# Row scores and row maxima two batches ahead of the column scores in a two-layer cross-attention kernel

## The chip, the cores and the metric

One core of one Trainium2 chip runs the whole program. The metric is the device time of one execution, in microseconds (us). A time is the median of several runs. Each profile page is one profiled execution.

## The reference

Sixteen batches of 112 tokens with 256 features pass four stages, each added to its input: cross-attention over 375 context rows, a mixture-of-experts network, a second cross-attention, and a feed-forward network whose operands are quantised to four-bit floats. The change concerns the two attention stages alone:

```python
q = (query @ Wq.T + bq).reshape(B, N, HEADS, HEAD_DIM)     # B 16, N 112, 16 heads of 16
k = (key @ Wk.T + bk).reshape(B, M, HEADS, HEAD_DIM)       # M 375
v = (value @ Wv.T + bv).reshape(B, M, HEADS, HEAD_DIM)
attn = softmax(einsum('bnhd,bmhd->bnmh', q, k) / 4, over m)   # layer 1: times -1/4
out = einsum('bnmh,bmhd->bnhd', attn, v).reshape(B, N, C) @ Wo.T + bo
```

## The kernel before

Layer 0 attention, the experts, layer 1 attention and the feed-forward network run one after the other. Each attention layer first projects keys and queries of all batches, splits them in two half-precision parts and stores them in DRAM (`kscr`, `qscr`). Then comes the part that is changed, one **body** per batch, b = 0 to 15, with a start-up pass (b = -1) ahead of them.

For every batch the scores are computed twice. TensorE computes them once with the query tokens on the partitions (**row scores**, `score_rows`, step `R`, eight pairs of heads, two matmuls each). VectorE takes the maximum over the context of each pair (`row_maximum`, L1226), splits the 16 maxima of a token in two half-precision parts (`split_maxima`, L1232 and L1233), TensorE turns them (`turn_maxima`, step `M`, L709), VectorE copies them (`copy_maxima`, L1241, into `mT`), and SyncE's queue writes them by two DMAs into rows 96 and 97 of the queries' tile (`flatten`, L380, `Qz<-mT`). Only then can the same scores be computed with the context on the partitions (**column scores**, `score_cols`, step `C`, L665, 12 units): the two extra rows subtract the maximum inside the matmul. ScalarE takes the exponentials (L999), TensorE multiplies by the values (step `A`, L679), and the tail of a batch (`S` turn sums, `T` turn values, `O` project out, L728) is done one body later.

The keys and queries of a batch come back from DRAM by `load_kq`: nine DMAs of SyncE's queue, three for keys (L367, `Kp<-kscr`) and six for queries (L372, `Qz<-qscr`), into one of `NR = 4` slots. `keys_here(b)` makes TensorE wait until all nine have landed. The first two batches are loaded by `load_first(0)` and `load_first(1)` between the last stores of the split parts; then SyncE waits until all stores have landed, and goes on with:

```python
load_kq(2)
flatten(0)
for b in range(B - 1):
    ...                      # wait for the values of batch b; context of batch b + 2
    load_kq(b + 3)           # b > 0: after the column scores of the bodies before b
    flatten(b + 1)
```

A queue is served in order, so whatever stands behind a waiting entry waits as well. This holds for each engine: the order of steps is written out by hand in `PE_FIRST`, `PE_ORDER`, `DVE_ORDER` and `ACT_ORDER`. In body b TensorE takes the row scores and the values (`V`, `W`) of batch b + 1 between the column scores of batch b. `score_rows` also waits until the maxima two pairs back have been taken (two pairs of PSUM banks), and for pair 1 until the maxima of the batch before were copied. In layer 1 VectorE quantises the weights of the last stage between its maxima, nine pieces per body.

Of the kernel before, what the change touches and what calls it, by code (L numbers as in the profile page):

```python
# [12 lines left out]
B, S, D = 16, 112, 256  # L13
M = 375
KC = 125
NJ = M // KC
H, HD = 16, 16
C2 = D // 128
PAIRS = H // 2
GT, GI = 4, 4  # L20
# [10 lines left out]

PE_FIRST = "R R V V R V V R W R W R R R M"
PE_ORDER = "R R V C C V R C V C R V C R S C R C W C W R C R C T A A C C M O A A"
DVE_ORDER = "max max max max max max normalise max max split copy residual"
ACT_ORDER = "exp exp exp exp values exp exp exp exp last exp exp turned exp exp sums"
# [58 lines left out]
def build(nc, x, ctxT, attn, wc, ebias, powers, wgu, wdn, fg, fu, fd, out):  # L96
    ctx = ExitStack()
    with ctx:
        def sb(name, shape, dt=F32):
            return ctx.enter_context(nc.sbuf_tensor(name, shape, dt))  # L100
# [45 lines left out]
        W = sb("W", [128, B * ET])  # L146
# [161 lines left out]
        def _(sp):  # L308
# [48 lines left out]
            for l in (0, 1):  # L357
                def load_values_ctx(b, par):
                    sp.dma_start(ctx_sb[par][:, :, :],
                                 ctxT[b].rearrange("(c p) m -> p c m", p=128)).then_inc(values_ctx_loaded[par], 16)  # L360
# [14 lines left out]
                def flatten(b):  # L375

                    sp.wait_ge(maxima_copied, B * l + b + 1)
                    q0 = b % NR * PAIRS * 2 * S
                    for part in (0, 1):
                        sp.dma_start(Qz[96 + part:97 + part, q0:q0 + PAIRS * 2 * S].rearrange("o (h q) -> o h q", q=S),  # L380
                                     mT[H * part:H * part + H, :]).then_inc(maxima_flattened, 16)
# [38 lines left out]

                load_kq(2)
                flatten(0)
                for b in range(B - 1):
                    if b + 2 < B:
                        sp.wait_ge(values_projected, 2 * (B * l + b + 1))
                        load_values_ctx(b + 2, b % 2)
                    if b + 3 < B:
                        if b > 0:
                            sp.wait_ge(col_scores_ready, NJ * GT * (B * l + b))
                        load_kq(b + 3)  # L430
                    flatten(b + 1)
                if l == 0:

                    def load_gate_up(e, par):
# [140 lines left out]
        def _(pe):  # L575
# [17 lines left out]
            for l in (0, 1):  # L593
                g0 = B * l
# [28 lines left out]
                with pe.Fori(0, B // 2 - 1) as i:  # L623
                    for k in (1, 2):
                        g = i * 2 + (g0 + k)
# [17 lines left out]
                def score_rows(g, p):  # L643

                    if g * PAIRS + p >= 2:
                        pe.wait_ge(row_maximum_taken, g * PAIRS + p - 1)
                    if p == 1 and g > 0:
                        pe.wait_ge(maxima_copied, g)
                    k0, q0 = (g % NR * PAIRS + p) * M, (g % NR * PAIRS + p) * 2 * S
                    for u in (0, 1):  # L650
                        last = mm(ps[0:S, 2 * (p % 2) + u, 0:M], Qz[0:96, q0 + u * S:q0 + (u + 1) * S],  # L651
                                  Kp[0:96, k0:k0 + M], start=True, stop=True)
                    last.then_inc(row_scores_ready, 1)
# [30 lines left out]
                def turn_sums(g):  # L684

                    pe.wait_ge(sums_copied, g + 1)
                    for t in range(GT):
                        last = nc.tensor.transpose(ps[0:S, 6, 128 * t:128 * t + 128], Ot[:, t, :], ident[:, :])
                    last.then_inc(sums_turned, 1)
# [17 lines left out]
                def turn_maxima(g):  # L707
                    pe.wait_ge(maxima_split, g + 1)
                    nc.tensor.transpose(ps[0:2 * H, 3, 400:400 + S // 2].bitcast(F16), mm16[0:S, :],  # L709
                                        ident16[0:S, 0:S]).then_inc(maxima_turned, 1)  # L710
# [20 lines left out]
                def keys_here(b):  # L731
                    pe.wait_ge(kq_loaded[b % NR], 9 * 16 * (B // NR * l + b // NR + 1))

                keys_here(0)
                for b in range(-1, B):
                    g = g0 + b
                    if 0 <= b < B - 1:
                        keys_here(b + 1)
                    rows, cols, sums = iter(range(PAIRS)), iter(range(NJ * GT)), iter(range(GT))
                    values = iter([(j, c) for j in range(NJ) for c in range(C2)])  # L740
                    for step in (PE_FIRST if b < 0 else PE_ORDER).split():
                        if step == "R" and b < B - 1:
                            score_rows(g + 1, next(rows))
                        elif step in ("V", "W") and b < B - 1:
                            project_values(g + 1, *next(values))
                            if step == "W":
                                values_begun = g + 2
                        elif step == "M" and b < B - 1:
                            turn_maxima(g + 1)
                        elif step == "C":  # L750
                            score_cols(g, next(cols))
                        elif step == "A":
                            sum_values(g, next(sums))
                        elif step == "S" and b > 0:
                            turn_sums(g - 1)
                        elif step == "T" and b > 0:
                            turn_values(g - 1)
                        elif step == "O" and b > 0:
                            project_out(g - 1)
                            outs_begun = g  # L760
# [102 lines left out]
            for k, (w, pieces) in enumerate(TURNS):  # L863
                if k >= 2:
                    pe.wait_ge(weights_copied, k - 1)
                for a, c, col in pieces:
                    if w < 2:
                        src, r, n = fq[0:FCH[a], (6 * w + a) * D + 128 * c:(6 * w + a) * D + 128 * c + 128], 128, FCH[a]
                    else:
                        at = 12 * D + a * FI + 128 * c  # L870
                        src, r, n = fq[:, at:at + FCH[c]], FCH[c], 128
# [246 lines left out]
        def _(dve):  # L1118
            V = nc.vector
# [63 lines left out]
            for l in (0, 1):  # L1183
                g0 = B * l
# [23 lines left out]
                with dve.Fori(0, B // 2 - 2) as i:  # L1208
                    for par in (0, 1):
                        g = i * 2 + (g0 + par)  # L1210
# [12 lines left out]
                def row_maximum(g, p):  # L1223

                    dve.wait_ge(row_scores_ready, g * PAIRS + p + 1)
                    V.tensor_reduce(ext[0:S, 2 * p:2 * p + 2], ps[0:S, 2 * (p % 2):2 * (p % 2) + 2, 0:M],  # L1226
                                    AX_X, red).then_inc(row_maximum_taken, 1)

                def split_maxima(g):

                    dve.wait_ge(row_maximum_taken, (g + 1) * PAIRS)
                    ch.link(V.tensor_scalar(mm16[0:S, 0:H], ext[0:S, :], -1.0, None, ALU.mult))  # L1232
                    V.scalar_tensor_tensor(mm16[0:S, H:2 * H], ext[0:S, :], -1.0, mm16[0:S, 0:H],  # L1233
                                           ALU.mult, ALU.subtract).then_inc(maxima_split, 1)

                def copy_maxima(g):

                    dve.wait_ge(maxima_turned, g + 1)
                    if g > 0:
                        dve.wait_ge(maxima_flattened, 32 * g)  # L1240
                    V.tensor_copy(mT[0:2 * H, :], ps[0:2 * H, 3, 400:400 + S // 2].bitcast(F16)).then_inc(maxima_copied, 1)  # L1241
# [17 lines left out]
                if l == 1:  # L1259
                    dve.wait_ge(ffn_weights_loaded, 16 * 5)  # L1260
                    dve.wait_ge(padding_set, 7)
                for p in range(PAIRS):
                    row_maximum(g0, p)
                split_maxima(g0)
                copy_maxima(g0)
                for b in range(B):
                    g, pairs, pieces = g0 + b, iter(range(PAIRS)), iter(range(9))
                    for step in DVE_ORDER.split():
                        if step == "max" and b < B - 1:
                            row_maximum(g + 1, next(pairs))  # L1270
                        elif step == "split" and b < B - 1:
                            split_maxima(g + 1)
                        elif step == "copy" and b < B - 1:
                            copy_maxima(g + 1)
                        elif step == "normalise" and b > 0:
                            normalise(g - 1)
                        elif step == "residual" and b > 0:
                            residual(g - 1, b - 1)
                        if l == 1 and step == "max":
                            quantise_weights(b, next(pieces))  # L1280
                    if l == 1:
                        quantise_weights(b, next(pieces))
# [4 lines left out]
                if l == 0:  # L1287
# [25 lines left out]
                    src, step = eq, 1  # L1313
                    while step < ET:
# [3 lines left out]
                        src, step = dst, 2 * step  # L1318
# [182 lines left out]
```

## Time and profile before

| | |
|---|---|
| median of 3 runs | 1109.3 us (1109.05 to 1110.9) |
| profiled execution, its own time | 1109.39 us |
| its span, first to last instruction | 1107.6 us, mean TensorE clock 0.958 of full |
| attention bodies of layer 0 | from about 90 to 310 us of the span |
| attention bodies of layer 1 | from about 705 to 933 us of the span |
| TensorE, VectorE, ScalarE busy over the span | 944.3, 696.9, 413.0 us |
| DMA traffic | 86.58 MB, nearly all by SyncE's queue |

Starts are counted from the first instruction. PE is TensorE, DVE is VectorE, ACT is ScalarE, SPq is SyncE's queue. A matmul row merges neighbours of one line; the bracket behind it is the idle time of the engine ahead of it and what ended that.

### The profile page before, as it was taken

The numbers are of one execution on the slowest core, as the hardware profiler recorded it, in microseconds if no ns is written. First come the engines' busy times: TensorE is split into PE (matmuls) and PEld (weight loads), VectorE is DVE, ScalarE is ACT, GpSimd is POOL, SyncE is SP. The second block draws the span as 40 slices with busy tenths as digits, with TensorE's granted clock in tenths as the row PEclk, the third lists the DMA queues.
The fourth block names the chain that finished last, engine by engine and source line by source line (L and its number), as shares of the span: only waits on it lengthen the run. The fifth ranks groups of instructions, "written<-read, shape, count | busy, mean of one in ns | idle before, by whom it ended". The sixth has DMA issues, their size and how long they took to land.

```text
span 1107.6 us, 24599 instructions
## 1 busy us (share of the span) xinstructions
PE 944.3 (85%) x7382; PEld 704.3 (64%) x7382; DVE 696.9 (63%) x1520; ACT 413.0 (37%) x966; POOL 136.5 (12%) x129
## 2 busy tenths in 40 slices
PE   3995999999988778989888866599999997798887
PEld 1663778788764365757766646377777775465555
DVE  4444677777548414343444455478888885799995
ACT  1341666666644430101101103256666665211111
POOL 7021000000012310000000000300000000344442
PEclk9997999999968999999999997799999999899999
DMA  9788444453115620201002121645354400000000
GB/s 272 195 231 178 91 94 84 85 104 78 58 42 139 190 72 24 62 24 47 28 24 76 38 82 42 136 82 100 85 99 88 90 16 3 0 12 12 12 12 17
DMA packets 129452, 86.58 MB, mean 78 GB/s; under 512 B 52195, under 2 KB 129123, under 8 KB 129379
## 3 DMA queue, kind: packets, MB, share of 16 engines
q1 hardware_dynamic: 129378, 85.58, 33.0%
q8 instruction: 49, 0.80, 0.3%
q14 instruction: 25, 0.20, 0.1%
HBM read 67.52 MB, written 17.79 MB: 77 GB/s over the span
## 4 chain that ended last, share of the span: by engine, by line
issue 36%; DVE 27%; PE 21%; DMA 6%; DVEq 4%; SPq 2%; POOL 2%; ACT 1%; POOLq 0%; ACTq 0%
PE ps L827 8%; DVE ext L1226 8%; PE ps L843 3%; DMA qscr<-qsp 2%; DVE Pr L1174 2%; DVE X L1375 2%; PE ps L589 2%; DMA Qz<-mT 2%; DVE Pr L1179 2%; DVE Pr L1177 2%; DVE amh L1406 1%; DVE Pr L1428 1%; PE ps L679 1%; POOL ksp L520 1%; PE ps L614 1%
## 5 line engine op out<-in xcount | busy, mean ns | idle before, releaser
L1226 DVE TENSOR_REDUCE ext<-ps 112x2 f32<-112x750 f32 x256 | 235.5, 933 | 57.7 <-PE ps L651 55.5
L999 ACT ACTIVATE Pr<-ps 125x448 f32<-125x448 f32 x384 | 199.1, 543 | 98.5 <-PE ps L665 85.0
L827 PE MATMUL ps<-xT,wgu 128*128 128x224 f32 x672 | 143.2, 364 | 16.6 <-issue 9.2
L827 PEld LDWEIGHTS ps<-xT,wgu 128*128 128x128 f32 x672 | 122.9, 191 | 38.8 <-issue 36.9
L665 PE MATMUL ps<-Qz,Kp 98*125 98x224 f16 x768 | 131.0, 266 | 16.2 <-DMA Qz<-mT 13.8
L651 PE MATMUL ps<-Kp,Qz 96*112 96x375 f16 x512 | 124.1, 334 | 13.4 <-DMA Qz<-qscr 12.2
L665 PEld LDWEIGHTS ps<-Qz,Kp 98*125 98x125 f16 x768 | 94.7, 137 | 49.9 <-DMA Qz<-mT 19.1
L719 PE MATMUL ps<-wv,ctx 128*125 128x256 f32 x384 | 121.2, 400 | 0.5 <-ACT Vx L1005 0.5
L589 PE MATMUL ps<-ctx,wk 128*128 128x375 f32 x256 | 95.9, 523 | 28.4 <-DMA bqk<-bqk 15.1
L1071 ACT ACTIVATE Pr<-ps 128x224 f32 x84 | 30.0, 357 | 227.3 <-PE ps L827 226.7
L1359 DVE TENSOR_TENSOR Pr<-Pr,ps (+1 forms) x84 | 32.6, 388 | 125.3 <-ACT Pr L1071 124.2
L843 PE MATMUL ps<-wdn,Pr 128*112 128x256 f32 x336 | 90.3, 393 | 22.0 <-DVE X L1375 17.0
L1375 DVE SCALAR_TENSOR_TENSOR X<-ps,W,X 112x256 f32<-112x256 f32 x168 | 73.6, 479 | 49.4 <-PE ps L843 21.0
L886 PE MATMUL ps<-Pr 128*112 128x352 f32 x256 | 85.5, 479 | 16.9 <-DVE Pr L1428 16.4
L589 PEld LDWEIGHTS ps<-ctx,wk 128*128 128x128 f32 x256 | 50.5, 207 | 64.3 <-DMA bqk<-bqk 15.1
L843 PEld LDWEIGHTS ps<-wdn,Pr 128*112 128x112 f32 x336 | 54.2, 176 | 51.5 <-issue 43.9
L679 PE MATMUL ps<-Pr,Vx 125*32 125x112 f32 x3072 | 86.9, 261 | 0.0
L651 PEld LDWEIGHTS ps<-Kp,Qz 96*112 96x112 f16 x512 | 61.3, 133 | 31.6 <-issue 19.0
L679 PEld LDWEIGHTS ps<-Pr,Vx 125*32 125x32 f32 x3072 | 71.4, 110 | 14.9 <-ACT Pr L999 5.5
L886 PEld LDWEIGHTS ps<-Pr 128*112 128x112 f32 x256 | 44.5, 183 | 47.8 <-DVE Pr L1428 20.3
L719 PEld LDWEIGHTS ps<-wv,ctx 128*125 128x125 f32 x384 | 64.0, 197 | 4.8 <-ACT Vx L1005 1.4
L512 POOL TENSOR_TENSOR X<-X,bo 112x256 f32 x32 | 22.5, 724 | 350.8 <-DVE xn L1148 350.3
(140 smaller groups left out, 1088.3 us busy)
## 6 DMA issues: line engine op xcount, KB each, us to landing
ctx<-ctxT SPq DMA_DIRECT2D x64, 375.0 KB, 3.8
Kp<-kscr SPq DMA_DIRECT2D x96, 187.5 KB, 4.2
kscr<-ksp SPq DMA_DIRECT2D x32, 375.0 KB, 4.3
wgu<-wgu SPq DMA_DIRECT2D x32, 256.0 KB, 2.7
Qz<-qscr SPq DMA_DIRECT2D x192, 28.0 KB, 4.0
wdn<-wdn SPq DMA_DIRECT2D x32, 128.0 KB, 2.0
qscr<-qsp SPq DMA_DIRECT2D x32, 112.0 KB, 4.0
X<-x_in SPq DMA_DIRECT2D x1, 1792.0 KB, 12.5
```

Source lines behind the costliest of these rows:

```text
L589: last = mm(ps[:, 4 * l + 2 * par + m, 0:M], wk[l][:, c, 128 * m:128 * m + 128], ctx_sb[par][:, c, :], start=(c == 0), stop=(c == C2 - 1))
L651: last = mm(ps[0:S, 2 * (p % 2) + u, 0:M], Qz[0:96, q0 + u * S:q0 + (u + 1) * S], Kp[0:96, k0:k0 + M], start=True, stop=True)
L665: last = mm(ps[0:KC, 4 + k % 2, u * 2 * S:(u + 1) * 2 * S], Kp[0:98, k0:k0 + KC], Qz[0:98, q0:q0 + 2 * S], start=True, stop=True)
L679: last = mm(ps[32 * q:32 * q + 32, 6, t * S:(t + 1) * S], Vx[g % 2][0:KC, j, h, :], Pr[g % 2][0:KC, j, h, :], start=(j == 0), stop=(j == N ...
L719: last = mm(ps[0:KC, 7, (j % 2) * D:(j % 2 + 1) * D], ctx_sb[g % 2][:, c, j * KC:(j + 1) * KC], wv[l][:, c, :], start=(c == 0), stop=(c == ...
L827: last = mm(ps[:, bass.ds((n & 1) + bank, 1), 0:CT], wgu_sb[par][:, q, EI * half_:EI * half_ + EI], xT2[:, q, c * CT:(c + 1) * CT], start= ...
L843: last = mm(ps[0:S, bass.ds((n & 1) * 2 + (4 + v // 2), 1), (v % 2) * D:(v % 2 + 1) * D], hE[par][c][:, v * S:(v + 1) * S], wdn_sb[par][:, ...
L886: last = mm(ps[0:S, bank + half_, 0:FI // 2], xqT[:, c, :], w[:, c, half_ * (FI // 2):(half_ + 1) * (FI // 2)], start=(c == 0), stop=(c == ...
L999: A(Pr[g % 2][0:KC, j, GI * t:GI * t + GI, :].rearrange("r h q -> r (h q)"), ps[0:KC, 4 + k % 2, 0:GI * S], ACT.Exp, scale=scale).then_inc ...
L1226: V.tensor_reduce(ext[0:S, 2 * p:2 * p + 2], ps[0:S, 2 * (p % 2):2 * (p % 2) + 2, 0:M], AX_X, red).then_inc(row_maximum_taken, 1)
L1359: V.tensor_tensor(h, h, ps[:, bass.ds((n & 1) + 2, 1), 0:CT].rearrange("p o q -> p (o q)"), ALU.mult).then_inc(expert_gated, 1)
L1375: last = V.scalar_tensor_tensor(xb, y.rearrange("q o d -> q (o d)"), W[0:S, bass.ds(e + b * ET, 1)], xb, ALU.mult, ALU.add)
```

## The change

`AHEAD = 2`: the row scores, row maxima and the flattening of a batch are done two bodies ahead of its column scores and not one. The values stay one body ahead. The start-up pass therefore handles the rows of batches 0 and 1, and bodies 14 and 15 have no rows, no maxima and no `M`. The waits for keys and queries move with them.

```diff
-PE_FIRST = "R R V V R V V R W R W R R R M"
+AHEAD = 2
+PE_FIRST = "R R V V R V V R W R W R R R M R R R R R R R R M"
...
                 load_kq(2)
                 flatten(0)
+                flatten(1)
                 for b in range(B - 1):
...
                         load_kq(b + 3)
-                    flatten(b + 1)
+                    if b + AHEAD < B:
+                        flatten(b + AHEAD)
...
-                keys_here(0)
                 for b in range(-1, B):
                     g = g0 + b
-                    if 0 <= b < B - 1:
-                        keys_here(b + 1)
-                    rows, cols, sums = iter(range(PAIRS)), iter(range(NJ * GT)), iter(range(GT))
+                    if b < 0:
+                        keys_here(0)
+                        keys_here(1)
+                    elif b < B - AHEAD:
+                        keys_here(b + AHEAD)
...
-                        if step == "R" and b < B - 1:
-                            score_rows(g + 1, next(rows))
+                        if step == "R" and b < B - AHEAD:
+                            score_rows(*next(scored))
...
-                        elif step == "M" and b < B - 1:
-                            turn_maxima(g + 1)
+                        elif step == "M" and b < B - AHEAD:
+                            turn_maxima(next(turned))
...
-                for p in range(PAIRS):
-                    row_maximum(g0, p)
-                split_maxima(g0)
-                copy_maxima(g0)
+                for n in range(AHEAD):
+                    for p in range(PAIRS):
+                        row_maximum(g0 + n, p)
+                    split_maxima(g0 + n)
+                    copy_maxima(g0 + n)
...
-                        if step == "max" and b < B - 1:
-                            row_maximum(g + 1, next(pairs))
+                        if step == "max" and b < B - AHEAD:
+                            row_maximum(g + AHEAD, next(pairs))
```

`split_maxima` and `copy_maxima` of VectorE's loop are shifted by `AHEAD` in the same way.

## Rows read from the trace of the kernel before

**Rows 1.** The page: the span.

```profile
span 1107.6 us, 24599 instructions
```

**Rows 2.** Waits from 83 to 312 us (layer 0): total, times, longest.

```profile
PE ps L665 <- DMA Qz<-mT: 7.9, 5, 5.1
```

**Rows 3.** Waits from 700 to 935 us (layer 1).

```profile
PE ps L709 <- DVE mm L1233: 8.9, 16, 1.6
...
PE ps L665 <- DMA Qz<-mT: 5.9, 6, 1.8
```

**Rows 4.** Order of time, start of layer 0: start, us, engine, what.

```profile
90.50 1.48 PE L651 MATMUL ps<-Kp,Qz 96*112 96x375 f16 x4 [5.24 <-DMA Qz<-qscr]
...
92.84 1.90 SPq L372 DMA_DIRECT2D Qz<-qscr  x2
...
97.84 3.48 DVE L1226 TENSOR_REDUCE ext<-ps 112x2 f32<-112x750 f32 x4 [0.28 <-PE ps L651]
...
101.78 0.22 PE L709 MATMUL ps<-ident,mm 112*32 112x112 f16 x1 [1.58 <-DVE mm L1233]
...
105.51 1.23 SPq L380 DMA_DIRECT2D Qz<-mT  x2
...
108.47 1.01 PE L665 MATMUL ps<-Qz,Kp 98*125 98x224 f16 x4 [5.14 <-DMA Qz<-mT]
...
120.52 0.85 PE L651 MATMUL ps<-Kp,Qz 96*112 96x375 f16 x4
...
122.93 0.60 PE L665 MATMUL ps<-Qz,Kp 98*125 98x224 f16 x4 [1.13 <-DMA Qz<-mT]
```

**Rows 5.** DMAs issued from 94 to 94.8 us; median us to landing last.

```profile
Qz<-qscr SPq DMA_DIRECT2D x1, 28.0 KB, 5.2
```

**Rows 6.** DMAs issued from 706.8 to 707.3 us, and the page's row of all.

```profile
Qz<-qscr SPq DMA_DIRECT2D x2, 28.0 KB, 4.5
...
Qz<-qscr SPq DMA_DIRECT2D x192, 28.0 KB, 4.0
```

**Rows 7.** Order of time, start of layer 1.

```profile
705.15 1.47 PE L651 MATMUL ps<-Kp,Qz 96*112 96x375 f16 x4 [6.93 <-DMA Qz<-qscr]
...
706.35 0.92 SPq L372 DMA_DIRECT2D Qz<-qscr  x2
...
716.39 0.22 PE L709 MATMUL ps<-ident,mm 112*32 112x112 f16 x1 [1.58 <-DVE mm L1233]
...
719.91 1.00 PE L665 MATMUL ps<-Qz,Kp 98*125 98x224 f16 x4 [1.78 <-DMA Qz<-mT]
...
732.19 0.85 PE L651 MATMUL ps<-Kp,Qz 96*112 96x375 f16 x4
```

**Rows 8.** Stretches, from copy L1241 to copy: length, busy (x instructions), PEclk, DMA.

```profile
core 0: us, PE busy (x) PEld busy (x) DVE busy (x) ACT busy (x) POOL busy (x), PEclk, DMA share, GB/s
108.47:113.46 4.99, 4.99 (x18) 4.00 (x19) 1.13 (x2) 2.07 (x4) 0.00 (x0) 0.50 1.09 205
...
144.07:156.29 12.22, 12.22 (x160) 10.03 (x161) 9.32 (x16) 8.06 (x18) 0.00 (x0) 1.00 0.48 95
156.29:169.37 13.08, 12.43 (x160) 9.95 (x161) 9.32 (x16) 8.06 (x18) 0.00 (x0) 1.00 0.43 90
...
731.14:744.68 13.54, 11.48 (x156) 9.19 (x146) 10.62 (x22) 8.17 (x18) 0.00 (x0) 1.00 0.47 85
...
757.91:770.88 12.97, 12.48 (x160) 10.02 (x161) 11.22 (x24) 8.05 (x18) 0.00 (x0) 1.00 0.49 89
783.86:797.81 13.95, 12.67 (x160) 9.95 (x161) 11.46 (x25) 8.06 (x18) 0.00 (x0) 1.00 0.35 83
```

**Rows 9.** Order of time, end of layer 0: bodies 14 and 15.

```profile
286.68 0.60 ACT L1005 ACTIVATE Vx<-ps 125x512 f32<-125x512 f32 x1 [0.21 <-PE ps L719]
...
292.50 1.12 PE L728 MATMUL ps<-wo,On 128*112 128x256 f32 x4
...
302.20 1.03 PE L728 MATMUL ps<-wo,On 128*112 128x256 f32 x4
```

**Rows 10.** Order of time, one body of layer 0: the copy, a key load's last DMAs.

```profile
219.19 0.20 DVE L1241 COPY mT<-ps 32x112 f16<-32x112 f16 x1 [0.66 <-PE ps L709]
221.41 0.85 PE L651 MATMUL ps<-Kp,Qz 96*112 96x375 f16 x4
...
224.62 0.92 SPq L372 DMA_DIRECT2D Qz<-qscr  x2
```

More of the change, by code:

```diff
@@ L732, in keys_here @@
                     pe.wait_ge(kq_loaded[b % NR], 9 * 16 * (B // NR * l + b // NR + 1))
-                keys_here(0)
                 for b in range(-1, B):
                     g = g0 + b
-                    if 0 <= b < B - 1:
-                        keys_here(b + 1)
-                    rows, cols, sums = iter(range(PAIRS)), iter(range(NJ * GT)), iter(range(GT))
+                    if b < 0:
[3 more added lines that the diff above has]
+                        keys_here(b + AHEAD)
+                    scored = iter([(g0 + n, p) for n in range(AHEAD) for p in range(PAIRS)] if b < 0 else
+                                  [(g + AHEAD, p) for p in range(PAIRS)])
+                    turned = iter(range(g0, g0 + AHEAD) if b < 0 else [g + AHEAD])
+                    cols, sums = iter(range(NJ * GT)), iter(range(GT))
                     values = iter([(j, c) for j in range(NJ) for c in range(C2)])
                     for step in (PE_FIRST if b < 0 else PE_ORDER).split():
-                        if step == "R" and b < B - 1:
-                            score_rows(g + 1, next(rows))
+                        if step == "R" and b < B - AHEAD:
+                            score_rows(*next(scored))
                         elif step in ("V", "W") and b < B - 1:
@@ L1268, in _ @@
                     for step in DVE_ORDER.split():
-                        if step == "max" and b < B - 1:
-                            row_maximum(g + 1, next(pairs))
[L1271 to L1274, printed above, removed]
+                        if step == "max" and b < B - AHEAD:
+                            row_maximum(g + AHEAD, next(pairs))
+                        elif step == "split" and b < B - AHEAD:
+                            split_maxima(g + AHEAD)
+                        elif step == "copy" and b < B - AHEAD:
+                            copy_maxima(g + AHEAD)
                         elif step == "normalise" and b > 0:
```

## The prediction

> **What bounds the kernel now.** I read the profile in this order: the page, the waits of each attention layer, the order of time at the start and end of a layer, and the length of each body. The span is 1107.6 us [rows 1], and the profiled execution took 1109.39 us, which is the median of the runs (1109.3) for all that can be told. So 1.8 us lie around the span, and a microsecond more on the chain is a microsecond more in the time.
>
> In the middle of layer 0 a body is 12.22 us long and TensorE is busy for all of it [rows 8]: it is the bound, and only a gap on it can be won. In the middle of layer 1 a body is 12.97 us. There the VectorE work of 11.22 us sets the pace together with a link over TensorE: `M` waits for the split maxima [rows 3], the next row scores come behind `M` in TensorE's queue, and the next maxima need those row scores.
>
> What the change aims at is the wait of the column scores for the flattened maxima, `Qz<-mT`: 7.9 us in 5 waits in layer 0 [rows 2], 5.9 us in 6 waits in layer 1 [rows 3]. The reader should see how uneven it is. One wait of 5.14 us stands in body 0 of layer 0, one of 1.78 us in body 0 of layer 1 [rows 4, 7]. In most bodies it is nil, because `O A A` and `R R V V` already cover the copy and the DMA. A few bodies are long: 13.08 us against 12.22, 13.95 against 12.97 [rows 8].
>
> **The change part by part.** I cut each layer in four pieces: until `M` of batch 0, from there until body 1 starts, bodies 1 to 13, and the last two bodies.
>
> *The first wait moves.* Before, the start-up pass begins when the nine DMAs of batch 0 are there: 90.50 us in layer 0, after a wait on `Qz<-qscr` [rows 4], 705.15 us in layer 1 [rows 7]. Now `keys_here(1)` stands right behind `keys_here(0)`, ahead of the first row score of batch 0, though no row of batch 1 is needed until after `M`. The last DMA of batch 1 is the second of the row at 92.84 (1.90 us for two): it is issued at about 94.3 us and takes 5.2 us to land [rows 4, 5], so the pass starts at 99.5 us, 9.0 us later. In layer 1 it is the second of the row at 706.35, issued at about 706.8, and takes 4.5 us [rows 6, 7]: 711.3 us, 6.2 us later. Everything of the layer stands behind this in TensorE's queue: row scores and values of batch 0, then VectorE and ScalarE, which wait for them. Nothing covers it, as all three have run out of projection work. Together **+15.2 us**. The bound below is a landing like the median of all such DMAs, 4.0 us [rows 6], which takes off 1.2 and 0.5 us (+13.5); the bound above adds the spread the other way, +17. I take the measured landings, since these very DMAs are issued at the same moment in both kernels: SyncE's queue waits for nothing of the start-up pass there.
>
> The Trainium skill (DMA: Bandwidth & Descriptors, "Latency and other measured facts") says that access to HBM takes far longer under high load than on average. The trace agrees: 5.2 us here against a median of 4.0 [rows 5, 6].
>
> *Rows of batch 1 in the start-up pass.* Before, from `M` of batch 0 to the first row score of body 1 it takes 120.52 - 101.78 = 18.74 us in layer 0 [rows 4] and 732.19 - 716.39 = 15.80 us in layer 1 [rows 7]. Now eight maxima lie in between. Four in a row take 3.48 us [rows 4], 0.87 each. The first starts about 0.7 us after `M`, as the copy comes ahead of it, and eight take 7.0. From the last maximum to `M` it is 101.78 - (97.84 + 3.48) = 0.5 us [rows 4], with the split in it, and body 0 follows: 8.3 us from one `M` to body 0, with 0.1 for that, in both layers. In layer 0 TensorE before worked 12.05 us from its first column score (108.47) to 120.52, of which 4.99 were at half clock [rows 4, 8], which cost 2.5; at full clock it is 9.55, and `R R V V` ahead of it is 1.28 (122.93 - 1.13 - 120.52): body 0 takes 10.8 us at full clock. In layer 1 the same way, 732.19 - 719.91 = 12.28, less 2.3 (half clock for 4.5 us, taken as in layer 0), plus 1.28: 11.3. To this I add 0.8 and 0.3 us for the clock: the row scores of batch 1 are spaced by the maxima, and TensorE stands before the second `M`. The bounds are nothing and the 2.5 us of before. That makes 8.3 + 10.8 + 0.8 = 19.9 against 18.74 (+1.2), and 8.3 + 11.3 + 0.3 = 19.9 against 15.80 (+4.1): **+5.3 us**. The 5.14 us wait is gone, but the eight maxima that fill its place are longer.
>
> The granted clock was 0.50 after the 5.14 us wait [rows 4, 8]. The Trainium skill (TensorE: Matmul & The Clock Gate, "HAM oscillation") has it that waits for DMAs make the clock fall and each restart cold; with the wait filled, the clock would stay up by that rule, and the sum would be 1.1 us less.
>
> *Bodies 1 to 13.* The wait on `Qz<-mT` gets a whole body of slack and goes. In layer 0 that gives 1.2 us in body 1 [rows 4], 0.9 us in each of two bodies like the one from 156.29 [rows 8], and 0.1 in another: 3.1. In layer 1 a body longer by 1.0 us occurs three times (like 783.86 [rows 8]), body 2 is longer by 0.3, and body 1 by 1.6: 13.54 for a stretch in which the `O` of about 1.05 us is missing behind the first copy [rows 8]. That is 4.8. Together **-7.9 us**. The loop over `M` in layer 1 stays: row scores of any later batch still come behind `M`, so its 12.97 us stay, and the 12.22 of layer 0 too.
>
> *Key loads.* The keys that a body needs at its start are now those that SyncE began to load one body earlier, not two. In steady layer 0 the copy is at 219.19, the last DMA of the load is issued at about 225.1 [rows 10], and lands 4.0 us later [rows 6]: 9.9 us after the copy. The next body starts 12.22 + 2.22 = 14.4 us after the copy [rows 8, 10]. The slack is 4.5 us, and a landing of 5.2 [rows 5] still leaves 3.3. At body 1 of each layer it is nearer: `load_kq(3)` now stands behind `flatten(1)`, and by the same count its last DMA lands some 10.2 us after the second `M`, while body 0 takes 10.8 and more. I cost it at 0; cover gone, it costs 1 us per layer.
>
> *The last two bodies.* Body 14 loses its eight `R`, eight maxima and `M`. Then ScalarE bounds it, as in body 15, where from one `O` to the next it takes 302.20 - 292.50 = 9.70 us [rows 9]. Body 14 still has the copies of the values, 0.60 us for the first [rows 9]: 10.3 us. Against 12.22 and 12.97 [rows 8] that is 1.9 and 2.7 us, and 0.1 of wait in each body 15: **-4.8 us**. The bounds are 3.5 and 5.5.
>
> The sum: 15.2 + 5.3 - 7.9 - 4.8 = +7.8 us, on 1109.4: **1117.2 us**.
>
> **The rivals.** *Key loads late in the steady bodies.* If the load of a batch, now due a body earlier, is held up in SyncE's queue by more than 3.3 us, each such body waits for it. Against it is the slack above; for it that bodies are now and then held up by 0.9 to 1.0 us in the DMAs [rows 8]. One to two us in three to four bodies of each layer: +6 to +9, that is 1120 to 1126.
>
> *The start is nearly free.* If the DMAs of batch 1 landed with those of batch 0, the first part would be nearer half of 15.2. Then the time is 1108 to 1112. Against it speaks that the last one of batch 1 is issued 3.8 us after the first row score of batch 0 had already begun [rows 4].
>
> *Faster: layer 1 drops to TensorE's pace.* If two batches of lead broke the link `M` - row scores - maxima, the bodies of layer 1 would fall from 12.97 to 12.22 us, 14 x 0.75 = 10.5 us less: 1106.5. It decides once the bodies of layer 1 lose more than 0.55 us each. For it speaks that `M` waits 8.9 us there in all [rows 3]; against it that the order in both queues is the same and only the batch number changes.
>
> **How the numbers follow.** Chances: 0.70 for the forecast (1112.5 to 1120.5), 0.12 for late key loads, 0.09 for the cheap start, 0.09 for the faster case. A measurement of this kernel tells about 0.2%, 2.2 us, from no change. The cheap start lies partly within that. Faster 0.09, same 0.06, slower 0.85. The range 1112 to 1121.5 leaves out the faster case, most of the cheap start and the worse half of the late loads.
>
> **What would show it.** In the profile after, the first row score of each layer should start at 99 to 100 us and 711 us (plus what layer 0 lost), ended by `Qz<-qscr`; the second `M` 8 us after the first; no wait on `Qz<-mT` in the bodies; bodies of 12.2 and 13.0 us without long ones; body 14 near 10.3 us. It is wrong if the first row score stays at 90 us, if `M` to `M` in layer 1 is under 12.5 us, or if a body waits for `Qz<-qscr`.

## The result and the profile after

The changed kernel takes 1123.0 us (median of 4 runs, 1121.35 to 1126.3) against 1110.1 us (4 runs, 1109.05 to 1112.78) of the kernel before: ratio 1.0117, 95% interval 1.0093 to 1.014. It is slower, by 12.9 us and not by the 7.8 forecast, and outside the range. The profiled execution took 1122.3 us. Its span, and the one wait on the keys of each layer (waits from 85 to 318 us and from 704 to 950 us: total, times, longest):

```profile
span 1120.5 us, 24597 instructions
```

```profile
PE ps L654 <- DMA Qz<-qscr: 12.2, 1, 12.2
```

```profile
PE ps L654 <- DMA Qz<-qscr: 14.4, 1, 14.4
...
PE ps L712 <- DVE mm L1241: 9.8, 16, 1.6
```

There is no row `Qz<-mT` any more, where before it had 7.9 and 5.9 us [rows 2, 3]; `M` (now L712) waits 9.8 us in layer 1, 8.9 before. And TensorE waits on `Qz<-qscr` once per layer only, so no body waits for late keys.

The start of layer 0 in order of time (L654 row scores, L1234 maxima, L712 `M`, L668 column scores, L722 values), to be held against [rows 4]:

```profile
94.70 0.92 SPq L373 DMA_DIRECT2D Qz<-qscr  x2
...
99.43 1.47 PE L654 MATMUL ps<-Kp,Qz 96*112 96x375 f16 x4 [12.18 <-DMA Qz<-qscr]
...
109.69 0.27 PE L712 MATMUL ps<-ident,mm 112*32 112x112 f16 x1 [1.58 <-DVE mm L1241]
...
110.81 7.50 DVE L1234 TENSOR_REDUCE ext<-ps 112x2 f32<-112x750 f32 x8 [0.60 <-PE ps L654]
...
113.70 1.73 PE L654 MATMUL ps<-Kp,Qz 96*112 96x375 f16 x4 [0.18 <-DVE ext L1234]
...
118.78 0.28 PE L712 MATMUL ps<-ident,mm 112*32 112x112 f16 x1 [1.45 <-DVE mm L1241]
...
118.99 1.50 PE L654 MATMUL ps<-Kp,Qz 96*112 96x375 f16 x4
...
121.14 0.95 PE L668 MATMUL ps<-Qz,Kp 98*125 98x224 f16 x4
```

And of layer 1, against [rows 7]:

```profile
711.77 0.92 SPq L373 DMA_DIRECT2D Qz<-qscr  x2
```

```profile
718.16 1.47 PE L654 MATMUL ps<-Kp,Qz 96*112 96x375 f16 x4 [14.41 <-DMA Qz<-qscr]
...
729.36 0.22 PE L712 MATMUL ps<-ident,mm 112*32 112x112 f16 x1 [1.58 <-DVE mm L1241]
...
738.05 0.27 PE L712 MATMUL ps<-ident,mm 112*32 112x112 f16 x1 [1.45 <-DVE mm L1241]
738.26 1.50 PE L654 MATMUL ps<-Kp,Qz 96*112 96x375 f16 x4
...
752.42 0.85 PE L654 MATMUL ps<-Kp,Qz 96*112 96x375 f16 x4
```

Two landmarks show in each: the row scores begin only once batch 1 is there too, and after `M` TensorE stands 0.18 us ahead of each four row-score matmuls (a maximum must have freed the banks) for the length of eight maxima. The clock of these stretches (column PEclk), as in [rows 8]:

```profile
core 0: us, PE busy (x) PEld busy (x) DVE busy (x) ACT busy (x) POOL busy (x), PEclk, DMA share, GB/s
99.43:109.69 10.26, 7.63 (x29) 4.93 (x29) 7.49 (x10) 0.98 (x2) 0.00 (x0) 0.83 0.51 114
109.69:118.99 9.30, 7.08 (x19) 2.42 (x19) 7.70 (x11) 0.00 (x0) 0.00 (x0) 0.50 0.00 1
110.00:123.00 13.00, 10.78 (x30) 5.25 (x31) 9.68 (x14) 0.98 (x2) 0.00 (x0) 0.50 0.09 23
118.99:131.74 12.75, 12.75 (x150) 9.94 (x150) 7.99 (x12) 6.94 (x14) 0.00 (x0) 0.83 0.48 91
156.00:168.21 12.21, 12.21 (x171) 10.03 (x159) 9.32 (x15) 8.06 (x17) 0.00 (x0) 1.00 0.50 96
...
731.00:744.00 13.00, 11.11 (x32) 6.00 (x33) 10.10 (x17) 1.52 (x3) 0.00 (x0) 0.50 0.20 51
738.26:752.42 14.16, 13.78 (x151) 10.67 (x150) 10.26 (x21) 6.94 (x14) 0.00 (x0) 0.78 0.45 83
791.00:803.97 12.97, 12.48 (x171) 10.04 (x163) 11.21 (x25) 8.05 (x17) 0.00 (x0) 1.00 0.42 89
```

From about the first `M` on TensorE is at its lower level of 1.2 GHz for 13 us and a little more in each layer (before, 4.99 us from the first column score on at that level in [rows 8]). Body 0 of layer 0 takes 12.75 us, that of layer 1 14.16. The steady bodies are as before, 12.21 and 12.97 us, now without long ones.

When does the clock fall? In the changed kernel, where `M` of layer 0 is at 109.69 us:

```profile
109.00:110.00 1.00, 0.31 (x2) 0.21 (x3) 0.57 (x4) 0.00 (x0) 0.00 (x0) 0.78 0.00 0
```

In the kernel before, where `M` is at 101.78 us, ahead of the wait of 5.14 us and in it:

```profile
101.78:103.00 1.22, 1.22 (x7) 0.80 (x7) 0.70 (x2) 0.00 (x0) 0.00 (x0) 1.00 0.52 147
103.33:108.47 5.14, 0.00 (x0) 0.00 (x0) 0.96 (x2) 0.00 (x0) 0.00 (x0) 0.50 0.57 116
```

In both kernels TensorE stands for 1.58 us ahead of this `M`. In the changed kernel the clock falls at some 109.6 us, in that idle time and ahead of any row score of batch 1; in layer 1 it falls between 730 and 732 us, shortly behind `M`. In the kernel before it falls at some 103.2 us: the wait of 5.14 us is at 0.50 from its first moment. So that wait did not bring the fall, and filling it could not prevent it. What differs is how long the clock stays down, some 14 us against 10 in layer 0, and 14 against 7 in layer 1.

The pieces of the difference, from the starts of the landmarks in the two traces:

| piece | forecast | measured |
|---|---|---|
| first wait: 6.28 to 13.22 us, 8.94 to 16.42 us behind the last query projection | +15.2 | +14.4 |
| start-up pass to the first `M`: 11.28 to 10.26 us, 11.24 to 11.20 | 0 | -1.1 |
| first `M` to body 1: 18.74 to 22.05 us, 15.80 to 23.06 | +5.3 | **+10.6** |
| bodies 1 to 13 | -7.9 | -8.2 |
| last two bodies | -4.8 | -3.4 |
| outside the attention bodies | 0 | +0.6 |
| sum | +7.8 | +12.9 |

The last row but one is the first loads of the program, 2.0 us later in this execution, less 1.4 us between and behind the layers. No part of the change reaches there.

### The profile page after: what moved, and what is told of

The parts are those of the page before. It is cut to its first block, busy times and chain, and to the rows that moved or that the text cites. A ratio compares the mean times of both kernels' runs of the same rounds, so it can differ in the third digit from the quotient of the medians.

```text
span 1120.5 us, 24597 instructions
## 1 busy us (share of the span) xinstructions
PE 950.2 (85%) x7382; PEld 704.2 (63%) x7382; DVE 696.2 (62%) x1520; ACT 411.7 (37%) x966; POOL 136.6 (12%) x129
## 4 chain that ended last, share of the span: by engine, by line
issue 36%; DVE 28%; PE 21%; DMA 5%; DVEq 4%; POOL 2%; ACT 2%; SPq 1%; POOLq 0%; ACTq 0%
DVE ext L1234 9%; PE ps L835 8%; DMA qscr<-qsp 3%; PE ps L851 3%; DVE Pr L1182 2%; PE ps L682 2%; DVE X L1384 2%; DVE Pr L1187 2%; DVE Pr L1185 2%; PE ps L731 2%; DVE amh L1415 1%; DVE Pr L1437 1%; PE ps L654 1%; DMA X<-x_in 1%; POOL ksp L523 1%
## 5 line engine op out<-in xcount | busy, mean ns | idle before, releaser
L1234 DVE TENSOR_REDUCE ext<-ps 112x2 f32<-112x750 f32 x256 | 234.7, 932 | 58.0 <-PE ps L654 55.0
L654 PE MATMUL ps<-Kp,Qz 96*112 96x375 f16 x512 | 129.5, 347 | 29.5 <-DMA Qz<-qscr 26.6
L668 PE MATMUL ps<-Qz,Kp 98*125 98x224 f16 x768 | 130.8, 265 | 3.0 <-ACT Pr L1007 2.8
L722 PE MATMUL ps<-wv,ctx 128*125 128x256 f32 x384 | 120.5, 399 | 0.6 <-ACT Vx L1013 0.6
L668 PEld LDWEIGHTS ps<-Qz,Kp 98*125 98x125 f16 x768 | 95.3, 138 | 34.8 <-ACT Pr L1007 8.5
L654 PEld LDWEIGHTS ps<-Kp,Qz 96*112 96x112 f16 x512 | 61.9, 137 | 54.4 <-issue 33.2
L722 PEld LDWEIGHTS ps<-wv,ctx 128*125 128x125 f32 x384 | 63.2, 196 | 4.7 <-ACT Vx L1013 1.5
```

The source lines that it names most:

```text
L668: last = mm(ps[0:KC, 4 + k % 2, u * 2 * S:(u + 1) * 2 * S], Kp[0:98, k0:k0 + KC], Qz[0:98, q0:q0 + 2 * S], start=True, stop=True)
L722: last = mm(ps[0:KC, 7, (j % 2) * D:(j % 2 + 1) * D], ctx_sb[g % 2][:, c, j * KC:(j + 1) * KC], wv[l][:, c, :], start=(c == 0), stop=(c == ...
```

## The experiments

The runs of the kernel before were spread wider beside the experiments (for instance 1104.4 to 1115.7 us in 19 runs), and the traces show one reason: the stretch from the end of the first attention layer to the last query projection of the second, which no experiment edits, varied from 385.0 to 394.2 us. So beside each ratio stands the **attention time**: from the start of the last row of query projections (L617) to the start of the last output projection (`O`) of a layer, both layers summed, from the profile. It is 458.9 us before and 471.3 us after.

Each kernel was profiled once, and in three of these executions TensorE's clock fell for a while in the last body of one layer. There the output projections of batches 13 and 14 start 10.63 us (changed kernel, layer 1), 11.5 us (mixed start, layer 0) and 11.75 us (one batch of lead with `flatten(0)` first, layer 1) apart. The same steps at full clock take 9.41, 9.41 and 9.66 us in other layers and executions. With what follows them this is 1.2, 2.8 and 2.8 us of the three attention times. It belongs to these executions and is put to no edit. The third of them:

```profile
905.54:917.29 11.75, 10.46 (x132) 7.59 (x132) 5.25 (x15) 6.51 (x15) 0.00 (x0) 0.77 0.01 3
```

The theories go by one letter in the expectations, and each is said there in words.

**The early wait undone.** The changed kernel, but TensorE waits for batch 1 only at its first row score.

```diff
                         keys_here(0)
-                        keys_here(1)
...
-                            score_rows(*next(scored))
+                            n, p = next(scored)
+                            if b < 0 and n == g0 + 1 and p == 0:
+                                keys_here(1)
+                            score_rows(n, p)
```

> The changed kernel, with the wait for batch 1's keys and queries moved behind the maxima of batch 0, to the first row score of batch 1. Theory A (the early wait is the largest part of the loss): each layer starts about as early as before; by the traces that gives back 6.9 us in layer 0 and 7.5 us in layer 1, less about 1 us by which the start-up pass was shorter after the longer wait: 1109 to 1111 us, level with the kernel before. Theory B (the loss is in the rows of batch 1 and the half clock, and the wait only moves elsewhere): under 5 us back, 1118 us or more.

Measured: 1109.35 us against 1113.89, ratio 0.997 (0.9946 to 0.9994), attention time 455.1 us.

```profile
94.08 1.47 PE L654 MATMUL ps<-Kp,Qz 96*112 96x375 f16 x4 [5.54 <-DMA Qz<-qscr]
...
706.44 1.47 PE L654 MATMUL ps<-Kp,Qz 96*112 96x375 f16 x4 [6.98 <-DMA Qz<-qscr]
```

The attention time is 16.2 us less. Of that 14.0 us are the two first waits (13.22 and 16.42 us behind the last query projection become 6.68 and 8.99), 1.2 us the fall of the clock in the changed kernel's last body, and the rest lies in the start-up. So one wait, moved by some lines, gives back more than the whole loss, and theory B falls. The rest of the change is worth a little (458.9 - 455.1 = 3.8 us).

**The early wait alone**, in the kernel before: `keys_here(1)` ahead of its start-up pass.

> The kernel before, one batch ahead, with only the early wait added: the keys and queries of batch 1 are waited for ahead of the first row score of batch 0. Theory A: 13 to 15 us slower than before (1123 to 1125 us), as much as the whole change cost. Theory B: under 5 us slower, since the rest of the start-up would be waiting anyway.

Measured: 1121.92 us, ratio 1.0079 (1.0053 to 1.0105), attention time 467.7 us, 8.8 more than before. The waits grow to 13.28 and 13.88 us, by 8.0 and 7.0 us. The whole loses less than theory A's 13 to 15 us, and more than theory B's 5, as SyncE's queue is by then through with `load_kq(2)`: from `M` to body 1 it takes 4.2 us less in layer 0.

```profile
101.08 1.47 PE L651 MATMUL ps<-Kp,Qz 96*112 96x375 f16 x4 [13.28 <-DMA Qz<-qscr]
111.72 0.22 PE L709 MATMUL ps<-ident,mm 112*32 112x112 f16 x1 [1.58 <-DVE mm L1234]
114.58 1.01 PE L665 MATMUL ps<-Qz,Kp 98*125 98x224 f16 x4 [0.43 <-DMA Qz<-mT]
```

Here the first column score comes 2.9 us after `M` and not 6.7 [rows 4]: most of the 5.14 us wait was two DMAs standing behind `load_kq(2)`, and a later start finds that done. So part of what two batches of lead were to win, the early wait wins too.

**Why from `M` to body 1 took twice the added time.** First the row scores of batch 1 in the start-up pass issued twice (same banks, same result), to see whether more work of this kind lifts the clock.

```diff
-                    for u in (0, 1):
+                    for u in (0, 1) * times:      # times = 2 for batch 1 in the start-up pass
```

> The changed kernel, with each row-score matmul of batch 1 in the start-up pass issued twice (16 matmuls more per layer, same results), to keep TensorE busier there. Theory C (the clock fell because the rows of batch 1 are spaced by the maxima, and half clock in body 0 costs 2 to 3 us per layer): the granted clock is at full in body 0, body 0 is 10.8 to 11.5 us in layer 0, and the time is 3 to 6 us below the changed kernel. Rival (the clock is low for another reason or costs nothing): no gain, or up to 3 us more for the added work.

Measured: 1130.57 us, ratio 1.0152 (1.0127 to 1.0178). Theory C expected the full clock here, and that failed. TensorE is busy for most of the stretch, for 7 and 8 us of it without a gap, and still gets the lower level until the second `M` and beyond:

```profile
114.00:121.00 7.00, 7.00 (x23) 3.88 (x21) 4.85 (x6) 0.00 (x0) 0.00 (x0) 0.50 0.00 0
736.00:744.00 8.00, 8.00 (x27) 4.39 (x25) 6.04 (x7) 0.00 (x0) 0.00 (x0) 0.50 0.00 0
```

Then another kind of work: behind each row score of batch 1, two single-precision matmuls of constants into an unused bank. Once with the late wait of the first experiment, once in the changed kernel itself.

```diff
                             score_rows(n, p)
+                            if b < 0 and n == g0 + 1:
+                                for _ in (0, 1):
+                                    mm(ps[:, 5, 0:D], wo[l][:, 0, 0:128], wv[l][:, 0, :], start=True, stop=True)
```

> e1 with two float32 matmuls of 128x256 on constant weights behind each row score of batch 1 in the start-up pass, written to a bank that nothing reads (32 more matmuls in all, results unchanged). Doubled row scores left the clock at half, so what is tested is whether another kind of matmul lifts it there. Theory C (half clock in body 0 is the mis-sized term): the clock rises before body 0, from the second turning of maxima to the first output projection it takes 2 to 3 us less than the 23.3 and 24.0 us of e1, and the time is within 2 us of e1, since the filler itself takes longer while the clock is still at half. Rival: the clock stays at half and the time is 4 to 8 us above e1.

> The changed kernel, both early waits kept, with two single-precision matmuls of 128 by 256 constants issued into an unused bank behind each row score of batch 1 in the start-up pass; it adds work and leaves none out. Theory C (the step that failed is the clock term: row scores alone leave TensorE at half clock through body 0): the clock is full within about 3 us of the first filler in both layers; from M of batch 0 to the first row score of body 1 22.1 us becomes 20 in layer 0 and 23.1 becomes 20.5 in layer 1, though the stretch from M to M gets up to 3 us longer by the filler itself; body 0 itself is 11.0 and 11.5 us instead of 12.8 and 14.2; the whole 0 to 4 us under the changed kernel, ratio to the kernel before 1.008 to 1.012. Rival (the longer body 0 is late key loads or PSUM banks, not the clock): body 0 stays at 12.8 and 14.2 us and the time is that of the changed kernel or more, ratio 1.012 to 1.016.

Measured: with the late wait 1112.85 us, ratio 0.9989 (0.9974 to 1.0005), attention time 456.6 us; in the changed kernel 1121.84 us, ratio 1.0121 (1.009 to 1.0152), attention time 470.2 us. The latter's stretches: the fill and body 0 of layer 0, the start of the fill of layer 1, its body 0, and the last body:

```profile
112.00:122.00 10.00, 9.41 (x49) 7.39 (x48) 7.63 (x12) 0.00 (x0) 0.00 (x0) 1.00 0.00 1
120.80:131.77 10.97, 10.97 (x150) 8.62 (x150) 7.98 (x12) 6.94 (x14) 0.00 (x0) 1.00 0.57 106
731.00:733.50 2.50, 2.50 (x8) 1.90 (x7) 1.11 (x2) 0.00 (x0) 0.00 (x0) 0.51 0.02 3
741.85:752.90 11.05, 10.67 (x142) 8.42 (x146) 10.08 (x21) 6.94 (x14) 0.00 (x0) 1.00 0.56 105
930.07:939.49 9.42, 8.17 (x133) 5.75 (x132) 4.68 (x13) 6.91 (x15) 0.00 (x0) 1.00 0.01 3
```

In layer 0 the clock was at full from one `M` to the other and beyond; in layer 1 it fell at the start of the fill and was back at full by 734 us, 8 us ahead of body 0. With the clock up, the second `M` to body 1 takes 131.77 - 120.80 = 10.97 us in layer 0 and 753.27 - 741.85 = 11.42 us in layer 1, against 12.96 and 14.37 in the changed kernel: 2.0 and 3.0 us are the clock's. With the late wait the same fill turns 13.40 and 13.38 us into 10.97 and 11.41. Nothing is won in all, as the fill makes the first `M` to the second longer (9.09 to 10.43 us, 8.69 to 12.11). The rival, late keys or full banks, falls: body 0 is short once the clock is up. Of the expected gain of 0 to 4 us none is seen in the whole (1.0121 against 1.0117), and the ratio alone would not decide between the theory and its rival; body 0 does.

**A mixed start.** The late wait, and the values moved between the row scores of batch 1.

```diff
-PE_FIRST = "R R V V R V V R W R W R R R M R R R R R R R R M"
+PE_FIRST = "R R R R R R R R M R R V R V R V R V R W R W R M"
```

> e1 with another order of TensorE in the start-up pass: the rows of batch 0 first and alone, the six value steps of batch 0 between the rows of batch 1. Theory C: the first maxima are ready 2 to 3 us earlier in each layer, the values are hidden in the time in which the rows of batch 1 wait for the maxima, and the clock stays up; 5 to 10 us below e1. Rival: VectorE's sixteen maxima set the pace and the clock stays at half, then 3 to 5 us below e1.

Measured: 1108.64 us, ratio 0.9947 (0.9924 to 0.9971), attention time 455.5 us, against 455.1 without the mix. Until body 1 begins, the mix saves 1.3 us in layer 0 and 1.1 in layer 1. Layer 0 still ends 1.5 us later, by the 2.8 us fall of the clock in its last body. So the mix is worth 2.4 us by these stretches, less than the 3 us at least of either theory, and the intervals of the two ratios overlap. It also bears on the clock. The start-up's first stretch, now row scores alone, is at the lower level throughout. Among the values the clock comes back (0.50 until 106 us, 1.00 from 107 to 113), falls once more for some 3 us, and after the second `M` body 0 takes 12.63 and 13.08 us, against 13.40 and 13.38 without the mix:

```profile
92.00:102.00 10.00, 6.64 (x16) 2.26 (x16) 7.40 (x10) 0.00 (x0) 0.00 (x0) 0.50 1.13 233
111.99:124.62 12.63, 12.63 (x150) 9.81 (x150) 7.99 (x12) 6.94 (x14) 0.00 (x0) 0.86 0.49 92
```

**SyncE's order alone.** The kernel before with `flatten(0)` ahead of `load_kq(2)`.

> The kernel before, with the flattening of batch 0 issued ahead of the key load of batch 2 in SyncE's queue. Theory D (the 5.14 us wait at the start of layer 0, the largest that the change aims at, comes from the order of SyncE's queue and not from too little lead): 3 to 3.5 us faster than before in layer 0, no change in layer 1, where the load is through by then; 3 us in all. Rival (the flattening is late because of the maxima): no change.

Measured: 1109.37 us, ratio 0.9949 (0.9928 to 0.997), attention time 457.4 us.

```profile
104.74 0.22 PE L709 MATMUL ps<-ident,mm 112*32 112x112 f16 x1 [1.58 <-DVE mm L1233]
...
105.29 1.23 SPq L380 DMA_DIRECT2D Qz<-mT  x2
106.57 0.57 SPq L367 DMA_DIRECT2D Kp<-kscr  x1
...
107.68 1.01 PE L665 MATMUL ps<-Qz,Kp 98*125 98x224 f16 x4 [0.56 <-DMA Qz<-mT]
```

The 5.14 us wait is 0.56 with two lines swapped. Layer 0 takes 3.1 us less, as expected; layer 1, where no change was expected, took 1.6 us more in this execution. The clock falls here too, though the long wait is gone, and stays down for some 7 us:

```profile
105.10:111.85 6.75, 6.19 (x21) 4.32 (x20) 2.82 (x4) 1.54 (x4) 0.00 (x0) 0.50 0.48 104
```

**Another order of the body**: two row scores of the next batch and their maxima come ahead of `O`, and their values and copies behind. One batch of lead, then two (late wait and mixed start), then both again with `flatten(0)` first.

```diff
-PE_ORDER = "R R V C C V R C V C R V C R S C R C W C W R C R C T A A C C M O A A"
-DVE_ORDER = "max max max max max max normalise max max split copy residual"
+PE_ORDER = "V C C V R C V C R V C R S C R C W C W R C R C T A A C C M R O R A A"
+DVE_ORDER = "max max max max max normalise max max split copy max residual"
...
+PE_FIRST = "R R V V R V V R W R W R R R M R R"                      # one batch of lead
+PE_FIRST = "R R R R R R R R M R R V R V R V R V R W R W R M R R"    # two
```

> One batch ahead as before, but the first two row scores of the next batch stand before the output projection and the value sums on TensorE, and VectorE takes the next maximum before it adds the residual. Theory E (layer 1 is bound by a loop: maxima, turning, then 2.5 us of other TensorE work, then row scores, then maxima): bodies of layer 1 fall from 12.97 us towards the 12.2 us of layer 0, layer 0 stays; 7 to 10 us faster than before. Rival (VectorE's own work bounds layer 1): bodies stay at 12.9 us or more, no change of over 2 us.

> e4 (two batches ahead, late wait, values among the rows of batch 1) with the order of e7. Theory E: 7 to 10 us faster than e4, and 1 to 4 us faster than e7 if two batches of lead are worth their start-up once the waits are placed well; if the lead costs as much as it gains, level with e7.

> The kernel with one batch of lead and the order of steps shifted so that two row scores of a batch and their maxima come ahead of the tail of the body before, now also with the flattening DMAs of batch 0 ahead of the key load of batch 2 in SyncE's queue. Theory D (what two batches of lead win with a late wait is mostly the wait on the flattened maxima at the start, and the queue's order wins it as well): the first column score 3 us after M instead of 6.7 in layer 0, 3 to 4 us less than the shifted order alone, ratio to the kernel before 0.991 to 0.994, within 0.2% of the same with two batches of lead. Rival (two batches of lead are worth something of their own in the bodies and at the end of a layer): 0.994 to 0.997, and 2 us or more behind two batches of lead.

> The kernel with two batches of lead, late waits, a mixed start and the shifted order, now also with the flattening DMAs of batch 0 ahead of the key load of batch 2. Theory D: no gain, since with two batches of lead nothing waits for these DMAs: ratio 0.990 to 0.994, as without it. Rival (the key load of batch 2, whose landing the third batch's row scores need, is now later and shows as a wait on the keys): 1 to 2 us more, 0.994 to 0.996. If it beats the kernel with one batch of lead of the same call by over 0.2%, the second batch of lead pays on its own.

| lead, SyncE's order | us | ratio to before | attention time |
|---|---|---|---|
| one | 1110.05 | 0.9958 (0.9936 to 0.998) | 454.9 |
| two | 1104.77 | 0.9919 (0.9896 to 0.9941) | 449.0 |
| one, `flatten(0)` first | 1099.05 | 0.9917 (0.9891 to 0.9943) | 451.7 |
| two, `flatten(0)` first | 1101.89 | 0.9943 (0.9918 to 0.9968) | 449.1 |

The first two and the last two rows were run beside different runs of the kernel before, so between them only the ratios compare. All four beat both kernels. A steady body of layer 1 is 12.70 us in each, as here with one and with two batches of lead:

```profile
785.12:797.82 12.70, 12.35 (x161) 10.04 (x160) 11.31 (x25) 8.05 (x17) 0.00 (x0) 1.00 0.39 91
```

```profile
780.46:793.16 12.70, 12.36 (x160) 10.05 (x161) 11.31 (x25) 8.06 (x18) 0.00 (x0) 1.00 0.50 92
```

So the loop `M` - row scores - maxima gave 0.27 us a body, whatever the lead, and not the 0.75 that would reach TensorE's pace of 12.22: the theory that this link alone holds layer 1 back fell. What limits the 12.70 us is not settled: TensorE is busy 12.36 of them, and VectorE 11.31. As to the lead: with `flatten(0)` first, two batches have 2.6 us less attention time than one, but 2.8 us of the latter's are the fall of the clock in its last body (the 11.75 us row above). Apart from that they are level (448.9 against 449.1): what two batches save in the long bodies, which only one batch of lead has (12.75 to 13.62 us), and in the last two, they pay in the longer start-up. The ratios of the runs (0.9943 against 0.9917, intervals overlapping) show no gain of two batches either. The first column score came 105.60 - 102.68 = 2.9 us after `M` with one batch of lead and `flatten(0)` first, as expected; with two the swap changed nothing (449.0 and 449.1), as expected. Without that order two batches win 5.9 us (454.9 - 449.0) in one execution each. The swap wins as much for one batch of lead once the fall of the clock is taken out (454.9 - 448.9 = 6.0). So here a swap in SyncE's queue wins what the second batch of lead wins, as far as one profile of each can show.

## Why the prediction was wrong: the clock of body 0

The sign, the main term and most small ones held; the size of one did not, and it took the time out of the range.

- *The first wait moves*: right. Forecast +15.2, measured +14.4; undoing it took 14.0 us off the two waits. The landings went opposite ways. The last query DMAs of batch 1 were issued at about 95.2 us and were there at 99.4, some 4.2 us, where 5.2 us had been taken; in layer 1 at about 712.2 us and there at 718.2, some 5.9 us, where 4.5 had been taken. The first lies near its bound below (4.0 us), the second above the 4.5 by more than the spread allowed for; the sum stayed within 13.5 to 17. The 5.2 us had been put beside a high load. While these DMAs were under way the mean DMA share was 1.03 in layer 0 and 1.01 in layer 1, and one landed in 4.2 and the other in 5.9 us, so the load that this column shows does not tell them apart.
- *Rows of batch 1 in the start-up pass*: **this step failed**. Of +5.3 forecast it came to +10.6. The work was counted rightly: body 0 at full clock 10.8 and 11.3 us, measured 10.97 and 11.42 with the fill. The clock term was not: 0.8 and 0.3 us, with nothing and the 2.5 us of before as bounds. Measured, it is 2.0 and 3.0 us in body 0 (12.96 - 10.97, 14.37 - 11.42), the second beyond the bound. Then from `M` to `M` 9.09 and 8.69 us in place of 8.3, in layer 0 because the first maximum starts 1.1 us after `M` (0.7 taken) and eight of them take 7.50 (7.0 taken). That too comes from the clock: each maximum takes the same time at either level, but at the lower one every second maximum waits 0.12 us for row scores (last section). I took it that filling the wait keeps the clock up, but for a small term; it did not, for 13 us in each layer. The clock and the pace of the maxima together came to 2.9 and 3.5 us (2.0 + 0.8 + 0.1, 3.0 + 0.4 + 0.1), both above the bound of 2.5. The profiled execution missed by 5.1 us in all, and this step by 5.3.
- *The rule that was weighed there*: the prediction set the 0.50 beside the 5.14 us wait, and weighed that filling it keeps the clock up. The Trainium skill (TensorE: Matmul & The Clock Gate, "HAM oscillation") has it that waits for DMAs make the clock fall. The traces do not bear that out at this place: before, the clock was down when the wait began; with `flatten(0)` first it fell without it; in the changed kernel it fell about at `M`, and no DMA is waited for from there until it is back. With the single-precision fill it stayed at 1.00 in layer 0. So what counted was the kind of work that filled the wait, and not that it was filled.
- *The gaps between the row scores*: the Trainium skill (TensorE: Matmul & The Clock Gate, "A second HAM failure mode: psum-queue depth-cycling") tells of a kernel that cycles through PSUM banks, with small idle times of TensorE between groups of matmuls, whose clock falls and rises again and again. The changed kernel has such gaps, 0.18 us ahead of each group, at a granted clock of 0.50. But the doubled row scores have none for 7 and 8 us and are at 0.50 as well, so the gaps are not what kept the clock down here.
- *The pass to the first `M`*: forecast 0, measured -1.1, nearly all in layer 0. There the pass's mean clock is 0.83, where before it was 0.74.
- *Bodies 1 to 13*: right, -8.2 against -7.9 (the terms named for layer 1 add up to 4.9 and not 4.8). No `Qz<-mT`, no long body, 12.21 and 12.97 us as said.
- *Key loads*: right, no body waits for `Qz<-qscr`.
- *The last two bodies*: -3.4 against -4.8. Body 14 takes 10.57 and 10.56 us where 10.3 was said. The rest is body 15 of layer 1, 10.63 us (9.67 before): TensorE fell to the lower level there for some 3 us.

```profile
929.31:939.94 10.63, 9.51 (x133) 6.80 (x131) 4.69 (x13) 7.01 (x15) 0.00 (x0) 0.84 0.01 2
935.50:939.50 4.00, 3.91 (x56) 2.87 (x56) 0.69 (x2) 2.44 (x6) 0.00 (x0) 0.57 0.03 6
```

The same instructions with the clock at full take 9.42 us in the kernel with the fill (shown above), and the late-wait kernel has 9.41. So it belongs to this execution, and is not put to the change. Without these 1.2 us the profiled execution would be at 1121.1 us, just inside the range of the forecast, with the step that failed as far off as before; whether the other runs had it too is not known.

- *The rivals*: late key loads and a start nearly free did not occur. The 1123.0 us lie in the range named for late key loads (1120 to 1126), but that is chance: its sign, a body that waits for `Qz<-qscr`, is absent. Its own terms, 6 to 9 us above 1117.2, would have given 1123 to 1126. The loop of layer 1 was not broken by the lead, as argued: 12.97 us stayed.

Open: what exactly keeps the clock down. Row scores, even without a gap for 8 us, did not lift it. It stayed up or came back among the matmuls of the fill, and it came back among the kernel's own value projections between the row scores in the mixed start. These are single-precision matmuls over 128 partitions, the row scores half-precision ones over 96; whether the kind of number or the shape decides was not tried.

## What to carry to other kernels

A wait that is written once for several items makes the first pay for the last: put each item's wait at its first use, and look for what stands behind it in the engine's queue. Before a wait is filled with lead, look in the queue that is late; the 5.14 us were two DMAs behind nine others, and swapping two lines took 4.6 us off the wait and 3.1 us off the layer. Where work fills a wait, don't reckon the restart at full clock unless a row shows that this very kind of work holds it; take the lower level through to the first stretch of another kind as the likely case, and its lift as the bound. And before a gain is read from one profile, look whether the clock of an unedited stretch differs between the two: here that was worth up to 2.8 us.

## What had not been expected of the hardware

- Row scores alone (96 by 112 by 375, half precision) never lifted TensorE from its lower level in the start-up pass, not even 8.00 us busy of 8.00. The lower level then lasted some 4 to 6 us into body 0, 13 us in all in both layers of the changed kernel, some 14 and 17 us with the row scores doubled. Single-precision matmuls of 128 by 128 by 256 between them held it at 1.00 in layer 0 (9.41 us busy of 10.00), and it came back among them in layer 1.
- Eight maxima one behind the other take 7.50 us at the lower level of TensorE's clock, where four at the upper level took 3.48 [rows 4]. VectorE is not slower within them. One maximum takes the same time in both (lowest, median and highest ns of the eight, then of the four):

```profile
L1234 DVE TENSOR_REDUCE ext<-ps x8: 928/935/939, 110.8 to 117.4; 112x2 f32<-112x750 f32 x8
```

```profile
L1226 DVE TENSOR_REDUCE ext<-ps x4: 929/929/940, 97.8 to 100.4; 112x2 f32<-112x750 f32 x4
```

  At the lower level every second maximum starts 0.12 us after the end of the one before (112.59 to 112.71 us, for instance), just behind the row scores that it reads, which end at 112.67.
- Two 28 KB DMAs at the same place of the queue landed in 3.9 us in layer 0 and 5.1 in layer 1 (medians of their issue windows):

```profile
Qz<-qscr SPq DMA_DIRECT2D x2, 28.0 KB, 3.9
```

```profile
Qz<-qscr SPq DMA_DIRECT2D x2, 28.0 KB, 5.1
```
